# Another order of loads, casts and projections in the attention stage of a two-layer transformer

**Trace summary.** How to read it: one execution, slowest core, us unless ns; L and a number is a source line. 1 busy time by engine, 2 the same in 40 slices (tenths; PEclk the granted TensorE clock), 3 DMA queues, 4 the chain that set the end, 5 groups by cost and what they waited for, 6 DMA issues and landing times.

```text
span 2673.7 us, 40642 instructions; the slowest of 8 cores (2641.7 to 2673.7 us)
## 1 busy us (share of the span) xinstructions
PE 2515.3 (94%) x12704; PEld 1167.9 (44%) x12704; DVE 1463.3 (55%) x3409; ACT 880.7 (33%) x1230; POOL 1012.5 (38%) x686
## 2 busy tenths in 40 slices
PE   6889997889999999989999999899999999999998
PEld 2334443434444344434444444344444444444443
DVE  3144344434446575757567755465666667664443
ACT  3333233232112144235315522344235315422420
POOL 0122111111002576557457721220457557744432
PEclk9999998989999999999999999999999999999999
DMA  9399999932984655466535545863646535633432
GB/s 193 40 184 170 155 157 174 179 96 90 241 224 165 172 192 182 177 153 207 185 139 194 207 174 180 205 172 109 227 145 207 194 136 191 211 132 138 153 114 79
DMA packets 129586, 443.97 MB, mean 166 GB/s; under 512 B 11904, under 2 KB 18048, under 8 KB 129376
## 3 DMA queue, kind: packets, MB, share of 16 engines
q1 hardware_dynamic: 99648, 386.84, 42.6%
q0 software_dynamic: 29728, 54.53, 17.0%
HBM read 397.03 MB, written 134.48 MB: 199 GB/s over the span
## 4 chain that ended last, share of the span: by engine, by line
PE 78%; DMA 7%; DVE 7%; issue 4%; ACT 2%; POOL 1%; SPq 1%; DVEq 0%; ACTq 0%; another core or an unknown queue 0%; POOLq 0%
PE PS L490 28%; PE PS L573 23%; PE PS L525 11%; PE PS L389 3%; DMA A<-x_in 3%; PE PS L434 3%; PE PS L410 3%; PE PS L377 2%; PE PS L367 1%; DMA A<-xa 1%; PE PS L456 1%; DMA A<-s_gu 1%; DVE BNS L766 1%; DMA s_gu<-A 1%; DVE BNS L763 1%
## 5 line engine op out<-in xcount | busy, mean ns | idle before, releaser
L490 PE MATMUL PS<-A 128*128 128x512 bf16 x4032 | 888.2, 383 | 25.3 <-DVE A L990 12.2
L573 PE MATMUL PS<-A 128*128 128x512 bf16 x3072 | 670.1, 379 | 0.0
L490 PEld LDWEIGHTS PS<-A 128*128 128x128 bf16 x4032 | 395.4, 99 | 516.1 <-issue 55.4
L573 PEld LDWEIGHTS PS<-A 128*128 128x128 bf16 x3072 | 299.2, 98 | 355.9 <-issue 0.4
L1479 POOL TENSOR_TENSOR A<-A 128x1024 f32<-128x1024 f32 x64 | 150.4, 2351 | 524.3 <-DVE A L1026 524.3
L525 PE MATMUL PS<-A 128*128 128x512 bf16 x1536 | 340.7, 380 | 0.0
L1421 POOL TENSOR_TENSOR A<-A 128x512 bf16<-128x512 f32 x144 | 183.1, 1272 | 301.9 <-DVE A L952 301.9
L1150 ACT ACTIVATE A<-PS 128x512 bf16<-128x512 f32 (+5 forms) x246 | 174.1, 726 | 343.9 <-PE PS L377 129.9
L1410 POOL TENSOR_TENSOR A<-A 128x1024 f32<-128x1024 f32 x32 | 75.2, 2350 | 544.1 <-ACT A L1193 544.1
L525 PEld LDWEIGHTS PS<-A 128*128 128x128 bf16 x1536 | 147.8, 98 | 178.3 <-issue 7.6
L990 DVE SCALAR_TENSOR_TENSOR A<-PS,A 128x512 f32<-128x512 f32 x144 | 99.6, 691 | 195.3 <-PE PS L490 157.3
(11 more groups left out here) (121 smaller groups left out, 2613.1 us busy)
## 6 DMA issues: line engine op xcount, KB each, us to landing
A<-s_gu SPq DMA_DIRECT2D x144, 896.0 KB, 5.1
A<-x_in SPq DMA_DIRECT2D x64, 512.0 KB, 19.3
A<-xa SPq DMA_DIRECT2D x64, 512.0 KB, 6.2
A<-xc SPq DMA_DIRECT2D x64, 512.0 KB, 6.8
s_gu<-A SPq DMA_DIRECT2D x48, 640.0 KB, 5.1
s_gu<-gu POOLq DMA_DIRECT2D x48, 512.0 KB, 65.5
A<-s_gu SPq DMA_DIRECT2D x96, 256.0 KB, 5.9
xa<-A SPq DMA_DIRECT2D x32, 512.0 KB, 14.4
```

The lines of the kernel that those rows point to most:

```text
L490: ins = pe.matmul(b, A[:, w + cc * 128:w + (cc + 1) * 128], A[:, x + cc * 512:x + (cc + 1) * 512], start=(fresh and cc == 0), stop=(cc == ...
L573: ins = pe.matmul(b, A[:, H0 + hc * 1024 + t * 128: H0 + hc * 1024 + (t + 1) * 128], A[:, WD0 + hc * 1024 + dh * 512: WD0 + hc * 1024 + (d ...
```

**Starting point.**

| | us |
|---|---|
| median of 3 runs | 2684.06 |
| lowest, highest | 2668.32, 2838.52 |
| profiled execution: span, no other time recorded for it | 2673.7 |
| spans of the 8 cores in it | 2641.7 to 2673.7 |

**Reference program.**

```python
x = x + ln(attn0(ln(x), Wq, Wk, Wv))      # causal, one head of 1024, T = 2048
x = x + ln(ffn0(ln(x), w_gate, w_up, w_down))   # int32 weights / 127, hidden 3072
x = x + ln(attn1(ln(x), W_Q, W_K, W_V, W_Kp, W_O, gamma, beta))
x = x + ln(ffn1(ln(x), w_gate, w_up, w_down))

def attn0(x, Wq, Wk, Wv):
    q, k, v = x @ Wq.T, x @ Wk.T, x @ Wv.T
    qk = causal(q @ k.T) / 32
    return softmax(qk) @ v
```

**Change tried.** The steps' projections follow tables (`X_ROWS`, `V_ROWS`, `G_ROWS`, `S_ROWS`) in place of conditions on n. In a sequence's first steps they take two tiles of x and of values each, and the products with M are spread two units at a time over the steps. Normalised tiles get eight buffers in place of two (for u below 32); Wq moves to the place where the exponentials and the first x tiles come later. TensorE begins with 140 products of the identity with itself, ScalarE with one small activation. GpSimd asks for the first half of Wv without waiting for a tile of x. The casts of layer 0's int32 weights stay in the attention, in another order; those of layer 1 and of its five matrices move to the gate/up and down passes, cut into 44 pieces of 256 rows.

```diff
--- before.py
+++ after.py
@@ -38,6 +38,23 @@
+X_ROWS = {0: (8, 9), 1: (10, 11), 2: (12, 13), 3: (14, 15), 4: (16,), 5: (17,), 6: (18,), 7: (19,),
+          16: (20, 21), 17: (22, 23), 18: (24, 25), 19: (26,), 20: (27,), 21: (28,), 22: (29,), 23: (30,), 24: (31,),
+          27: (32, 33), 28: (34, 35), 29: (36, 37), 30: (38, 39)}
+V_ROWS = {1: (8, 9), 2: (10, 11), 3: (12, 13), 4: (14, 15), 5: (16,), 6: (17,), 7: (18,), 8: (19,),
+          17: (20, 21), 18: (22, 23), 19: (24, 25), 20: (26,), 21: (27,), 22: (28,), 23: (29,), 24: (30,), 25: (31,)}
+G_ROWS = {n: (n // 4 + 1, (2 * (n % 4), 2 * (n % 4) + 1)) for n in range(16)}
+G_ROWS.update({18: (5, (0, 1, 2, 3)), 19: (5, (4, 5, 6, 7)), 21: (6, (0, 1, 2)), 22: (6, (3, 4, 5)), 23: (6, (6, 7)),
+               25: (7, (0, 1, 2)), 26: (7, (3, 4, 5)), 27: (7, (6, 7))})
+S_ROWS = {0: (16, 17), 1: (18, 19), 2: (20, 21), 3: (22, 23), 4: (24,), 5: (25,), 6: (26,), 7: (27,),
+          16: (28, 29), 17: (30, 31), 26: (32, 33), 27: (34, 35), 28: (36, 37), 29: (38, 39)}
+WARM = 140
+CASTS_FIRST = 8
+CAST_DOWN = {B: (0, 1, 2, 3, 4, 5) for B in (0, 1, 2)}
+CAST_GROUPS = {1: (3, 5, 8, 10, 13, 15, 18, 20, 22), 2: (3, 5, 8, 10, 13, 15, 18, 20, 22),
+               3: (3, 6, 9, 11, 13, 15, 18, 21)}
...
@@ -118,7 +135,7 @@
         def GT0(g):
             return kb(40 + 8 * (g % 2))
-        M0, WV0, WQ0, WK0 = kb(96), kb(112), kb(188), kb(40)
+        M0, WV0, WQ0, WK0 = kb(96), kb(112), kb(128), kb(40)
...
         def P0(n):
...
@@ -133,6 +150,8 @@
         def XS0(u):
+            if u < 32:
+                return kb(188 + 2 * (u % 8))
             if u < 40:
...
@@ -436,7 +455,12 @@
+            def warm_up():
+                for _ in range(WARM):
+                    pe.matmul(PS[:, 5 * 512:5 * 512 + 128], IDN, IDN, start=True, stop=True)
             def attention():
+                warm_up()
                 for t in range(4):
...
@@ -464,19 +488,14 @@
                     scores(n)
-                    if 4 <= n < 28:
-                        x_tile(n + 4)
-                    if 27 <= n < 31:
-                        x_tile(32 + 2 * (n - 27))
-                        x_tile(33 + 2 * (n - 27))
+                    for t in X_ROWS.get(n, ()):
+                        x_tile(t)
                     if n:
                         weighted(n - 1)
-                    if 5 <= n < 29:
-                        values(n + 3)
-                    if n < 4:
-                        queries(1, range(2 * n, 2 * n + 2))
-                    elif n % 4 == 3 and n < 31:
-                        queries(n // 4 + 1, range(8))
+                    for t in V_ROWS.get(n, ()):
+                        values(t)
+                    if n in G_ROWS:
+                        queries(*G_ROWS[n])
                 p_tiles(31)
...
@@ -854,10 +873,13 @@
             def attention():
                 dv.wait_ge(S["consts"], 32)
-                for u in range(0, 8, 2):
+                for u in range(2):
+                    x_stats((u,))
+                    normal([("x", u)], 1)
+                for u in range(2, 16, 2):
                     x_stats((u, u + 1))
                     normal([("x", u), ("x", u + 1)], 1)
-                    if u % 4 == 2:
+                    if u in (2, 6):
                         for t in range(u - 2, u + 2):
...
@@ -872,12 +894,9 @@
                         dv.reduce_max(NM[:, n % 2:n % 2 + 1], PS[:, 0:nk], axis=AX.X, negate=True).then_inc(S["negmax"], 1)
-                    if 4 <= n < 28:
-                        x_evac(n + 4)
-                    if 27 <= n < 31:
-                        x_evac(32 + 2 * (n - 27))
-                        x_evac(33 + 2 * (n - 27))
-                    us = (n + 6,) if 2 <= n < 26 else (32 + 2 * (n - 26), 33 + 2 * (n - 26)) if 26 <= n < 30 else ()
+                    for t in X_ROWS.get(n, ()):
+                        x_evac(t)
+                    us = S_ROWS.get(n, ())
                     if us:
...
@@ -1139,7 +1158,9 @@
                 ac.wait_ge(S["nb"], cnt)
-                if 2 <= u < 40:
+                if 8 <= u < 32:
+                    wait_fill(ac, ("X", u - 8))
+                elif 34 <= u < 40:
                     wait_fill(ac, ("X", u - 2))
...
@@ -1160,14 +1181,15 @@
             def attention():
+                ac.wait_ge(S["consts"], 32)
+                ac.activation(out=A[:, kb(205):kb(205) + 1], in_=IDN[:, 0:1], func=AF.Identity)
                 for t in range(4):
...
                         values(t, (dh,))
-                        if dh == 0 and t < 2:
-                            normalise(t + 4)
-                normalise(6)
+                        if dh == 1 and t:
+                            normalise(t + 3)
                 normalise(7)
...
@@ -1176,15 +1198,20 @@
                              scale=QK_SCALE)
-                queries(0, range(8))
+                        if hf == 1 and cc % 2:
+                            normalise(8 + cc // 2)
+                for dc in range(8):
+                    queries(0, (dc,))
+                    if dc % 2:
+                        normalise(12 + dc // 2)
                 for n in range(33):
...
                                       accum_out=LS[:, n % 2:n % 2 + 1]).then_inc(S["exp"], 1)
-                    if 5 <= n < 29:
-                        values(n + 3)
+                    for t in V_ROWS.get(n, ()):
+                        values(t)
                     if n:
...
@@ -1192,13 +1219,10 @@
                                       ).then_inc(S["o_apply"], 1)
-                    us = (n + 6,) if 2 <= n < 26 else (32 + 2 * (n - 26), 33 + 2 * (n - 26)) if 26 <= n < 30 else ()
-                    for u in us:
+                    for u in S_ROWS.get(n, ()):
                         normalise(u)
-                    if n < 4:
-                        queries(1, range(2 * n, 2 * n + 2))
-                    elif n % 4 == 3 and n < 31:
-                        queries(n // 4 + 1, range(8))
+                    if n in G_ROWS:
+                        queries(*G_ROWS[n])
...
             def x_evac(u):
...
@@ -1369,11 +1393,18 @@
         def gpsimd_program(po):
-            def cast_raw(l, i):
-                for to in (0, 3584):
-                    of = to and 1024
-                    po.dma_start(out=s_gu[l][i * 256:(i + 1) * 256, to:to + 1024],
-                                 in_=gu[l][i * 256:(i + 1) * 256, of:of + 1024]).then_inc(S["wraw%d" % l], 16)
+            def cast_half(l, i, h):
+                to, of = ((0, 0), (3584, 1024))[h]
+                po.dma_start(out=s_gu[l][i * 256:(i + 1) * 256, to:to + 1024],
+                             in_=gu[l][i * 256:(i + 1) * 256, of:of + 1024]).then_inc(S["wraw%d" % l], 16)
+            def cast_piece(p):
+                if p < 24:
+                    cast_half(1, p // 2, p % 2)
+                else:
+                    w, r = divmod(p - 24, 4)
+                    po.dma_start(out=s_l1w[w][r * 256:(r + 1) * 256, :], in_=l1w[w][r * 256:(r + 1) * 256, :],
+                                 max_dma_last_dim=4096).then_inc(S["cast_w"], 16)
...
             def input_sums(B, p):
...
@@ -1390,21 +1421,19 @@
             def attention():
-                for i in range(2):
-                    po.wait_ge(S["x_in%d" % i], 16)
                 for dst, src, sem, lo, hi in ((WV0, wvt0, "wv_in0", 0, 512), (WV0, wvt0, "wv_in1", 512, 1024),
...
                                               (WK0, wk0, "wk_in0", 0, 512), (WK0, wk0, "wk_in1", 512, 1024)):
+                    if lo or dst != WV0:
+                        po.wait_ge(S["x_in%d" % (dst != WV0)], 16)
                     po.dma_start(out=A[:, dst:dst + 8192].rearrange("p (c d) -> p c d", d=1024)[:, :, lo:hi],
                                  in_=src.rearrange("(c p) d -> p c d", p=128)[:, :, lo:hi]).then_inc(S[sem], 16)
+                for i in range(CASTS_FIRST):
+                    cast_half(0, i // 2, i % 2)
                 for n in range(32):
-                    if n < 24 and n % 2 == 0:
-                        cast_raw(0, n // 2)
-                    if n % 5 == 3 and n < 25:
-                        po.dma_start(out=s_l1w[n // 5][:, :], in_=l1w[n // 5][:, :], max_dma_last_dim=4096
-                                     ).then_inc(S["cast_w"], 16)
-                    if n < 16 and n % 2:
-                        cast_raw(1, n // 2)
+                    i = CASTS_FIRST + n - 4
+                    if CASTS_FIRST <= i < 24:
+                        cast_half(0, i // 2, i % 2)
                     po.wait_ge(S["xr_in%d" % (n % 4)], 16 * (n // 4 + 1))
...
@@ -1468,6 +1497,8 @@
                     chain_gamma(B, g)
+                    if g in CAST_GROUPS.get(B, ()):
+                        cast_piece(next(pieces))
...
             def down(B):
...
@@ -1479,8 +1510,8 @@
                         input_sums(B + 1, SUM_AT[j])
-                    if B < 2 and j > 5:
-                        cast_raw(1, 8 + 2 * B + j - 6)
```

(17 more changed lines are left out.)

**Outcome.** Change in run time: +1.8%.

The changed kernel takes 2721.97 us (median of 5 runs, 2715.16 to 2967.84) against 2675.39 us before (median of 5: the three runs given above and two more). The ratio is 1.0176, with a 95% interval of 1.0151 to 1.0201: slower by 1.8%, some 47 us. The comparison leaves out runs in which one die ran at a lower clock. The profiled execution took 2722.84 us, its span is 2721.2 us.

The account below looks back on a forecast made before the run. TensorE was taken to bound the kernel, held up in the attention by waits. Waits 49 + clock 12 + opening 5 - cast pieces 5 = 61 us less gave 2623 us, range 2590 to 2660, with chance 0.60 of faster by over 2%.

Parts of the forecast that it names:

- 61 us promised, waits and clock together: Attention: 49 us of TensorE's waits from 120 to 650 us, plus 12 us from a higher granted clock.
- 44 cast pieces go into passes with a DMA share of 0.55: Feed-forward passes: DMA engines and GpSimd (busy 197.94 of 340 us) have room; some weight-group loads land later, charged 5 us.
- three quarters of the 64.8 us: Attention, 120 to 650 us: of TensorE's 64.8 us of waits, nearly all for ScalarE, 49 us go.
- Wv asked for at once should bring 5 us: Opening: asking for Wv at once wins 5 us of 26 us in which TensorE idles.
- The granted clock should rise from 0.94 towards the 0.99 of the passes: Disturbed stretches, roughly 240 us of products: fewer stops raise the clock; 5% is 12 us.
- The identity products cost nothing: Opening: they cost nothing while TensorE has nothing else to do.
- The way to the other side: Gate/up issues delay TensorE 26 us, half the attention's gain returns: 17 us less, 2667 us; chances 0.37 within 2%, 0.03 slower.

**Why the prediction was wrong.**

The forecast was 2623 us, faster by 61; the kernel became about 47 us slower. The main cause is the place of the layer 1 casts. **In gate/up passes 1 to 3 they cost 34 us**: put back where they were before the change, with all else as changed, these passes took 455 us in place of 489, and the kernel's ratio to before fell from 1.0176 to 1.0041. The second cause is the opening: eight casts of layer 0 issued ahead of the x tiles cost 28 us between the product of M and the scores; put off, that stretch fell from 72.0 to 44.0 us. Of the 108 us between forecast and outcome, the attention's steps make up about 49 (61 us promised, waits and clock together, and 12 won), the gate/up passes 29 and the opening 28.

Point by point:

- *"44 cast pieces go into passes with a DMA share of 0.55 ... Both have room ... I charge 5 us."* This step failed: it sized the term at a seventh of the 34 us measured. Eight of the 44 pieces had run in these down passes before, so 36 were new. A mean share says nothing of how late one load may be. A load of a weight group is issued 8.4 us before its first product and landed after a median of 4.7 us; with pieces in flight the median became 7.3 us, and 8 of 21 loads in one pass took longer than 8.4 us (2 of 21 before). Those stop TensorE: 46.0 us of waits for such loads on the slowest core, 8.8 before. The Trainium skill, DMA: Bandwidth & Descriptors, section "SWDGE vs HWDGE vs iDMA", says that a DMA engine goes round-robin between its internal queues, so that a casting transfer and a plain load share it. The trace agrees in that a load slows but is not stopped by a piece. The other half of the sentence, room on GpSimd, held: an issue took 0.59 us, and with no piece issued in a gate/up pass, all of them in the down passes, the gate/up passes still took 175.2, 173.1 and 160.3 us.
- *"I expect three quarters of the 64.8 us to go: 49 us."* This failed too: the steps became 12 us shorter. Moving the casts alone did shorten them by 26 us, and on one core VectorE's wait for x tiles fell from 22.7 to 5.7 us and TensorE's at the products with M from 29.3 to 11.7 us. But TensorE's waits of 10.7 us each at the transposes and at the products with the values did not hang on these casts and stayed. The tables with eight buffers, added to that, made the steps longer again, 521.1 us in place of 506.8, and they bring a wait of their own. In steps 0 to 15 each step ends in two query products that fill the two PSUM banks. ScalarE copies them only after it has applied the output scale and, in steps 0 to 7, normalised one or two tiles, and the next step's transposes want a bank (37.0 us, 18 waits; 2.4 us each even in the steps without a tile to normalise). With these copies moved ahead, in a kernel that had the other losses undone, this wait fell from 34.1 to 5.0 us and step 27 came 38 us earlier; 30 of these were lost again at the end of the steps, to rows of x that come back from DRAM late. What the tables do bring is that the steps no longer depend on the layer 1 casts (521.1 us without and 520.9 us with them).
- *"Wv asked for at once should bring 5 us".* The opening did bring 5 us up to the product of M (63.6 to 58.4 us); whether by Wv or by another of its edits was not tried. The forecast looked no further. ScalarE's program now had, among its copies of M and of the first query products, the normalising of x tiles 8 to 15. These tiles were asked for behind 4 MB of casts, landed after a median of 23.3 us, and ScalarE stopped with TensorE's banks unread, for 7.9 and 17.4 us.
- *"The granted clock should rise from 0.94 towards the 0.99 of the passes ... 5% is 12 us."* It rose to 0.96 from 334 to 468 us, and fell from 0.99 to 0.97 from 1000 to 1340 us, where TensorE had new stops.
- *"The identity products cost nothing".* True: the product of M began at 57.6 us without them and at 57.8 to 58.4 us with them.
- *The way to the other side* was named as GpSimd held up by its issues, at about 1 us for each piece. The direction was right, and the size near (34 us for the 26 pieces in the gate/up groups), by luck: the mechanism is the late load.

**What to carry to other kernels.**

Before moving DMA work into a stage with spare DMA share, take from the trace how long before its use a load there is issued and how long it takes to land: 8.4 against 4.7 us leaves 3.7 us, less than the 11.1 us that a 512 KB cast took, and the few latest loads decide, not the median. When waits are to go, ask of each what ends it, count one that two edits cure once, and look for the next wait in line (here a PSUM bank released late in an in-order program). And a wait for a far-ahead tile, put between copies that free a bank, turns a late load into a stop of TensorE.

**What was unexpected of the hardware.**

- Casts that are issued in one stage run on in the next: with sixteen pieces issued in a down pass of 87 us the casting queue held 53.4% of the DMA engines in the first 40 us behind it, and the gate/up passes were longer (175.2 us) than with pieces issued inside them (168.0 us).
- The granted clock of the profile read 1.00 from 0 to 26 us in a kernel that began without products, and yet the transposes at its start ran at half pace: sixteen of 128 columns took 2.14 us, as long as in the changed kernel at a reading of 0.50 (2.15 us), where sixteen took 1.06 us later on (at 161 us). The Trainium skill, TensorE: Matmul & The Clock Gate, Part 1, says that the array starts at 1.2 GHz until it has been busy. The durations agree, the column does not show it. The identity products shortened the first two groups of eight transposes (0.61 against 1.01 us each), but TensorE then waited 5.9 us for the next tile, its clock read 0.50 from 20 to 26 us, and the next sixteen were as slow as in the kernel without them. Without the identity products (reading 1.00) and then with them (reading 0.50):

```profile
23.41 2.14 PE L384 MATMUL PS<-IDN,A 128*128 128x128 bf16 x16 [4.70 <-ACT A L1165]
```
```profile
23.61 2.15 PE L386 MATMUL PS<-IDN,A 128*128 128x128 bf16 x16 [5.90 <-ACT A L1167]
```
